# Retention scores from even and odd features in separate tiles, and ternary weights made on VectorE

### What does this kernel compute?

```python
# retention, 8 heads of 128 features, the first 64 of each rotated
Q, K, V = heads(X @ W_Q), heads(X @ W_K), heads(X @ W_V)
Q, K = rope(Q), rope(K)   # pairs (2i, 2i+1): x1*cos - x2*sin, x2*cos + x1*sin
Q, K, V = silu(Q), silu(K), silu(V)
A = einsum('bhqc,bhkc->bhqk', Q, K) * D          # D: decay, 0 above the diagonal
out = (swapaxes(A, -2, -1) @ V).sum(axis=1)      # then group norm, 16 groups of 8

# ternary weights of the last layer, for w_up and w_down (65,536 values each)
alpha = mean(abs(w))
w_t = sign(w) * (abs(w) > 0.5 * alpha)
w_q = w + (w_t - w)
```

### What was edited?

The weights of retention are laid out anew on the host: `q_rot` and `k_rot` hold the even features of all heads in their first 256 columns and the odd ones in the last 256, so that each 128-column product gives 32 features of four heads; the swapped copies are gone. VectorE multiplies the one bank by sine and by cosine and combines halves. Silu is applied once to each full tile. A head's scores are now a 64-row product of the kept features and four 32-row products of the rotated ones (two of even features, two of odd ones, over the two groups of four heads this is 32 products), all accumulating; one signal follows the last. The ternary steps move from GpSimd to VectorE, three instructions for each tile, placed in the first cross attention and before the end of the experts; the absolute values move ahead on ScalarE, the copy of the expert selection (`repeater`) moves behind, and the sum over partitions moves into the first cross attention. The last unit's sums in each cross attention get a bank of their own.

```diff
-RET, NRET = columns(("q_swap", 512), ("q_rot", 512), ("q_kept", 512), ("k_swap", 512), ("k_rot", 512), ("k_kept", 512),
-                    ("v", 1024))
+RET, NRET = columns(("q_rot", 512), ("k_rot", 512), ("q_kept", 512), ("k_kept", 512), ("v", 1024))
...
+        def sums_in(a, u):
+            return bank(1 if u == UNITS[a] - 1 else 7, 2 * S)
...
@@ TensorE: sums
-                    if n:
+                    if 0 < u < units - 1:
                         pe.wait_ge(s["at_log"], n)
...
@@ TensorE: weigh
+                    if n == 1:
+                        pe.wait_ge(s["te_abs"], 2)
+                        one(bank(6, 2 * S + 2)[:, 2 * S:], ones_f[:], wabs[:])
...
@@ TensorE: after cross(0, XATT0)
-            pe.wait_ge(s["te_abs"], 2)
-            one(bank(1, 2), ones_f[:], wabs[:]).then_inc(s["te_sum"], 1)
...
@@ TensorE: retention
-            for kind, first in (("q", 1), ("k", 4)):
-                for b, name in enumerate(("swap", "rot", "kept")):
-                    for p in range(4):
-                        last = one(bank(first + b)[:, p * S:(p + 1) * S], part(ret, RET, f"{kind}_{name}", p * 128, 128),
-                                   hT[:])
-                    last.then_inc(s["re_" + kind], 1)
+            for b, name in ((1, "q_rot"), (6, "k_rot"), (2, "q_kept"), (3, "k_kept")):
+                for p in range(4):
+                    last = one(bank(b)[:, p * S:(p + 1) * S], part(ret, RET, name, p * 128, 128), hT[:])
+                last.then_inc(s["re_" + name], 1)
             one(bank(7), hT[:], part(ret, RET, "v", 0, BANK)).then_inc(s["re_v"], 1)
-            pe.wait_ge(s["re_qrot"], 1)
+            pe.wait_ge(s["re_qrot"], 2)
             one(bank(1), hT[:], part(ret, RET, "v", BANK, BANK)).then_inc(s["re_v"], 1)
 
-            for i, b in enumerate(SCORES):
-                if i < 2:
-                    pe.wait_ge(s["re_qs"], 3 + i)
-                    pe.wait_ge(s["re_ks"], 3 + i)
-                for p in range(2):
-                    h = 2 * (i // 2) + p
-                    last = one(bank(b)[:, p * S:(p + 1) * S], r_heads[i % 2][0][:, h, :], r_heads[i % 2][1][:, h, :])
-                last.then_inc(s["re_a"], 1)
+            def head_scores(h, tile, rows_, i, first):
+                at = h // 4 * S
+                return mm(bank(SCORES + h % 4)[:, at:at + S], tile[0][rows_, i, :], tile[1][rows_, i, :], start=first,
+                          stop=(i >= 2 and tile is r_rot), skip_group_check=True)
+
+            pe.wait_ge(s["re_qks"], 1)
+            pe.wait_ge(s["re_kks"], 1)
+            for h in range(RH):
+                head_scores(h, r_kept, halves[h % 2], h // 2, h < 4)
+            pe.wait_ge(s["re_qrs"], 1)
+            pe.wait_ge(s["re_krs"], 1)
+            for part_ in range(4):
+                for i in range(4):
+                    last = head_scores(4 * (part_ % 2) + i, r_rot, slice(32 * i, 32 * i + 32), part_, False)
+            last.then_inc(s["re_a"], 1)
...
@@ VectorE
+            def ternary(i, name, steps):
+                w = part(ffn, FFN, name)
+                for step in steps:
+                    if step == 0:
+                        dve.wait_ge(s["te_thr"], 1)
+                        V.scalar_tensor_tensor(out=t_gt[i][:], in0=w, scalar=thr[:, i:i + 1], in1=w, op0=ALU.is_gt,
+                                               op1=ALU.subtract).then_inc(s["te_above"], 1)
+                    if step == 1:
+                        dve.wait_ge(s["te_above"], i + 1)
+                        V.scalar_tensor_tensor(out=t_lt[:], in0=w, scalar=thr_n[:, i:i + 1], in1=t_gt[i][:], op0=ALU.is_lt,
+                                               op1=ALU.subtract).then_inc(s["te_below"], 1)
+                    if step == 2:
+                        dve.wait_ge(s["te_below"], i + 1)
+                        V.tensor_tensor(w, w, t_lt[:], ALU.subtract).then_inc(s["te_all" if i else "te_up"], 1)
...
@@ VectorE: normalise
+                    if n == 1:
+                        dve.wait_ge(s["at_weighed"], pair_no(a, 2 * u + 1) + 1)
+                        total = bank(6, 2 * S + 2)[:, 2 * S:]
+                        V.tensor_scalar(thr[:], total, 0.5 / (D * DFF), None, ALU.mult)
+                        V.tensor_scalar(thr_n[:], total, -0.5 / (D * DFF), None, ALU.mult).then_inc(s["te_thr"], 1)
...
@@ VectorE: end of cross
-                for u in range(units - 2, units):
-                    normalise(u)
+                if a == 0:
+                    ternary(0, "up", range(3))
+                normalise(units - 2)
+                if a == 0:
+                    ternary(1, "down", (0,))
+                normalise(units - 1)
...
@@ VectorE: experts, retention
             weighted(3)
+            dve.wait_ge(s["te_up"], 1)
+            ternary(1, "down", (1, 2))
             dve.wait_ge(s["mo_out"], 1)
...
-            for i, (kind, first) in enumerate((("q", 1), ("k", 4))):
-                for n, (t_, b, name) in enumerate(((t_sin, first, "sinA"), (t_cos, first + 1, "cosA"))):
-                    dve.wait_ge(s["re_" + kind], n + 1)
+            even, odd = slice(0, 2 * S), slice(2 * S, 4 * S)
+            for i, (kind, b) in enumerate((("q", 1), ("k", 6))):
+                dve.wait_ge(s[f"re_{kind}_rot"], 1)
+                for t_, name in ((t_sin, "sinA"), (t_cos, "cosA")):
                     mul(split(t_[i][:], 4), split(bank(b), 4), wide(row(name), 4)).then_inc(s[f"re_{kind}rot"], 1)
                 dve.wait_ge(s[f"re_{kind}rot"], 2)
-                add(t_rot[i][:], t_cos[i][:], t_sin[i][:]).then_inc(s[f"re_{kind}sum"], 1)
-            for i, b in enumerate(SCORES):
-                dve.wait_ge(s["re_a"], i + 1)
-                mul(split(r_a[:, 2 * i * S:2 * (i + 1) * S], 2), split(bank(b, 2 * S), 2), wide(row("decay"), 2))\
+                V.tensor_tensor(t_rot[i][:, even], t_cos[i][:, even], t_sin[i][:, odd], ALU.subtract)
+                add(t_rot[i][:, odd], t_cos[i][:, odd], t_sin[i][:, even]).then_inc(s[f"re_{kind}sum"], 1)
+            dve.wait_ge(s["re_a"], 1)
+            for i in range(4):
+                mul(split(r_a[:, 2 * i * S:2 * (i + 1) * S], 2), split(bank(SCORES + i, 2 * S), 2), wide(row("decay"), 2))\
                     .then_inc(s["re_ad"], 1)
...
@@ ScalarE: cross
-                    if a == 0 and u == 1:
-                        repeater()
-                    if a == 0 and u == 2:
+                    if a == 0 and u == 0:
                         absolutes()
                 inverses(units - 1)
+                if a == 0:
+                    repeater()
...
@@ ScalarE: retention
-            for i, (kind, first) in enumerate((("q", 1), ("k", 4))):
-                done = s[f"re_{kind}s"]
-                kept, turned = split(bank(first + 2), 4), split(t_rot[i][:], 4)
-                for signal, n, src, even, odd in ((f"re_{kind}", 3, kept, high, low), (f"re_{kind}sum", 1, turned, low, high)):
-                    act.wait_ge(s[signal], n)
-                    A(r_even[i][even], src[even], ACT.Silu).then_inc(done, 1)
-                    A(r_odd[i][odd], src[odd], ACT.Silu).then_inc(done, 1)
+            for i, (kind, b) in enumerate((("q", 2), ("k", 3))):
+                act.wait_ge(s[f"re_{kind}_kept"], 1)
+                A(r_kept[i][:], split(bank(b), 4), ACT.Silu).then_inc(s[f"re_{kind}ks"], 1)
+
+            def rotated(i, kind):
+                act.wait_ge(s[f"re_{kind}sum"], 1)
+                A(r_rot[i][:], split(t_rot[i][:], 4), ACT.Silu).then_inc(s[f"re_{kind}rs"], 1)
+            ...
+            rotated(0, "q")
+            retained(0, 7)
+            rotated(1, "k")
+            retained(1, 1)
...
@@ GpSimd
-            ternary(0, "up")
             root(RETENTION)
             pool.wait_ge(s["ln_norm"], RETENTION)
             biased(3, "gnb")
-            ternary(1, "down")
```

More of the change, by code:

```diff
@@ L116 @@
     "mo_hw", "mo_out",
-    "re_q", "re_k", "re_v", "re_qrot", "re_krot", "re_qsum", "re_ksum", "re_qs", "re_ks", "re_vs", "re_a", "re_ad",
+    "re_q_rot", "re_k_rot", "re_q_kept", "re_k_kept", "re_v", "re_qrot", "re_krot", "re_qsum", "re_ksum",
+    "re_qks", "re_kks", "re_qrs", "re_krs", "re_vs", "re_a", "re_ad",
     "re_out", "gn_var", "gn_ln", "gn_rstd",
-    "te_abs", "te_sum", "te_thr", "te_gt", "te_lt", "te_up", "te_all", "ff_root", "ff_up", "ff_g", "ff_sq", "ff_ms", "ff_rms", "ff_dn",
+    "te_abs", "te_thr", "te_above", "te_below", "te_up", "te_all", "ff_root", "ff_up", "ff_g", "ff_sq", "ff_ms", "ff_rms", "ff_dn",
     "y_ok",
@@ L218, in build_program @@
         t_cos, t_sin, t_rot = ([cut(2 * n + i) for i in range(2)] for n in range(3))
-        r_even, r_odd = ([cut(2 * n + i).rearrange("p (h t) -> p h t", h=4) for i in range(2)] for n in (3, 4))
-        r_heads = (r_even, r_odd)
-        SCORES = (2, 3, 5, 6)
+        r_rot, r_kept = ([cut(2 * n + i).rearrange("p (h t) -> p h t", h=4) for i in range(2)] for n in (3, 4))
+        SCORES = 2
         r_a, r_v = cut(10, 2), sb("r_v", [S, RH * D])
```

(43 more changed lines are left out.)

### What did one profiled run look like?

One profiled execution on the slowest core, in us unless ns is written; L12 is line 12 of the kernel. 1 busy time (PEld: TensorE's weight loads), 2 busy tenths in 40 slices (PEclk: granted clock), 3 DMA queues, 4 the chain that ended last, 5 costly groups with the idle time before them and its releaser, 6 DMA issues.

```text
span 110.9 us, 2287 instructions; the slowest of 8 cores (108.9 to 110.9 us)
## 1 busy us (share of the span) xinstructions
PE 95.7 (86%) x725; PEld 71.3 (64%) x725; DVE 54.9 (49%) x169; ACT 51.0 (46%) x109; POOL 34.0 (31%) x38
## 2 busy tenths in 40 slices
PE   4962796399999989998999998995999998998990
PEld 1441772398768767865998974982954676574480
DVE  3483048206884711352678632695654397014332
ACT  1304095133448995167975100177930353554080
POOL 0211035200035060039998207983212100401000
PEclk9999579959999999999999999999999999999999
DMA  1899689999999710000000000000000000000000
GB/s 46 135 250 208 207 325 391 353 322 309 308 373 330 307 50 0 6 0 0 0 3 0 0 0 9 0 0 0 0 0 0 6 0 0 0 9 3 0 0 24
DMA packets 2878, 11.02 MB, mean 99 GB/s; under 512 B 442, under 2 KB 1458, under 8 KB 2226
## 3 DMA queue, kind: packets, MB, share of 16 engines
q1 hardware_dynamic: 2722, 10.79, 30.9%
q10 hardware_dynamic: 144, 0.09, 0.3%
HBM read 10.81 MB, written 0.07 MB: 98 GB/s over the span
## 4 chain that ended last, share of the span: by engine, by line
PE 56%; DVE 13%; issue 9%; ACT 7%; DMA 7%; SPq 2%; POOL 1%; POOLq 1%; DVEq 1%; ACTq 0%
PE psum L329 33%; DMA xat_sb<-xat 7%; PE psum L519 3%; PE psum L539 3%; PE psum L638 3%; DVE arena L764 2%; PE psum L548 2%; DVE nmax L885 2%; PE psum L501 2%; PE psum L487 2%; ACT ln_sum L1190 2%; PE psum L705 2%; DVE arena L767 1%; PE psum L349 1%; PE psum L490 1%
## 5 line engine op out<-in xcount | busy, mean ns | idle before, releaser
L329 PE MATMUL psum<-warm_b 128*128 128x512 bf16 (+1 forms) x70 | 18.6, 400 | 1.8 <-DVE warm_b L792 1.5
L329 PEld LDWEIGHTS psum<-warm_b 128*128 128x128 bf16 x70 | 7.0, 105 | 9.0 <-issue 4.6
L1329 POOL TENSOR_TENSOR p_s<-p_c,p_l 128x512 f32<-128x512 f32 x4 | 5.1, 1279 | 20.2 <-ACT p_l L1182 19.0
L1294 POOL TENSOR_TENSOR rstd<-ag,half_n 128x1 f32<-128x1 f32 x6 | 3.3, 552 | 21.6 <-DVE ag L777 17.4
L767 DVE TENSOR_TENSOR o_t<-psum,inverse 128x128 f32<-128x128 f32 x12 | 2.9, 286 | 12.8 <-ACT inverse L1194 12.8
L1103 ACT ACT_TABLE_LOAD x6 | 7.7, 1283 | 2.4 <-DVE v L806 2.3
L329 PE MATMUL psum<-hT,moe_sb 128*128 128x128 f32 (+1 forms) x68 | 8.4, 278 | 0.0
L329 PE MATMUL psum<-hT,xat_sb 128*128 128x128 f32 x48 | 7.5, 327 | 0.8 <-DVE hT L915 0.8
L329 PEld LDWEIGHTS psum<-hT,xat_sb 128*128 128x128 f32 x48 | 7.1, 239 | 1.4 <-issue 1.4
L329 PEld LDWEIGHTS psum<-hT,moe_sb 128*128 128x128 f32 (+1 forms) x68 | 7.8, 189 | 0.1
L885 DVE TENSOR_REDUCE nmax<-psum 128x4 f32<-128x992 f32 x6 | 7.1, 1186 | 0.5 <-PE psum L470 0.5
(11 more groups left out here) (227 smaller groups left out, 212.3 us busy)
## 6 DMA issues: line engine op xcount, KB each, us to landing
xat_sb<-xat SPq DMA_DIRECT2D x4, 512.0 KB, 9.7
ret_sb<-ret SPq DMA_DIRECT2D x1, 2048.0 KB, 26.0
xat_sb<-xat SPq DMA_DIRECT2D x1, 1280.0 KB, 13.2
down_sb<-down SPq DMA_DIRECT2D x1, 1152.0 KB, 20.8
moe_sb<-moe SPq DMA_DIRECT2D x1, 1104.0 KB, 15.2
moe_sb<-moe SPq DMA_DIRECT2D x1, 1024.0 KB, 17.5
rows_sb<-rows SPq DMA_DIRECT2D x1, 632.0 KB, 11.7
ffn_sb<-ffn SPq DMA_DIRECT2D x1, 512.0 KB, 12.0
```

The costliest lines, as they stand in the source:

```text
L329: return mm(out, w, m, start=True, stop=True)
L1294: P.tensor_tensor(rstd[:, 0:1], ag[:, 1:2], half_n[:], ALU.pow).then_inc(s["ln_rstd"], 1)
L1329: P.tensor_tensor(p_s[:], p_c[u % 2][:], p_l[u % 2][:], ALU.add).then_inc(s["at_added"], 1)
```

### How fast was the old version?

| what | value |
|---|---|
| time, median of 3 runs | 112.53 us (112.41 to 112.81) |
| profiled execution: time, span of its slowest core | 112.48 us, 110.9 us |
| spans of the 8 cores | 108.9 to 110.9 us |
| granted clock, mean of each core | 0.951 to 0.998 |
| busy: TensorE products, VectorE, ScalarE, GpSimd | 86%, 49%, 46%, 31% |
| chain that ended last: TensorE, VectorE, issue, ScalarE, DMA | 56%, 13%, 9%, 7%, 7% |

### Did it help?

The edit saved 3.0% of the run time.

The changed kernel takes 109.47 us, median of 4 runs (108.80 to 111.42); the kernel before takes 112.67 us on the same measure (112.53 us over the first three runs). The ratio is 0.9702, 95% interval 0.9605 to 0.9799: faster by 3.0%. Every ratio in this text leaves out executions in which the cores of one die ran longer at a lower granted clock or that took over 1.5% more than the fastest of the same kernel (here 111.42 us after and 119.24 us before), so it can differ from the ratio of the medians.

The account below looks back on a forecast made before the run. Around retention the end was taken to wait on a chain through VectorE, ScalarE and TensorE. From 112.5 us, 1.4 us gained there and 0.2 us upstream gave 110.9 us, range 110.1 to 112.2.

Parts of the forecast that it names:

- That the sums would shrink once GpSimd left: Retention's rotary sums on VectorE: each pair of half-width sums about 0.85 us instead of 1.74 and 1.79 us.
- When the rotated scores can start: Retention: k sum at about 74.3 us, one Silu, rotated scores from about 75.2 us, 2.1 us earlier than 77.29.
- kept products: Retention scores on TensorE: the kept halves, 8 x 0.11 us, hide before the k Silu.
- What the rotated scores cost: Retention scores on TensorE: 32 rotated products of 32 rows take 2.2 us, between 1.8 and 3.5 us by overlap.
- products in four row groups overlap: Rotated score products: 1.8 us if four overlap fully, 3.5 us if only two do; 2.2 us taken.
- The output behind the scores: End of retention: four VectorE products at 0.44 us, to 79.3 us; last output pair ends at 79.9 us.
- the forecast gain of 1.4 us: Retention as a whole: last output pair ends at 79.9 us against 81.3 us before, 1.4 us gained.
- Ahead of retention: Upstream of retention: 0.2 us gained in the first cross attention; moved absolute sums and ternary steps absorbed by slack or idle stretches.
- The threshold product: Tail of the first cross attention: the product, up to 0.28 us ahead of the next keys, leaves, gaining 0.2 us.
- The moved absolute sums: Upstream of retention: they may push one exponential by 0.5 us, which slack was expected to absorb.
- VectorE's ternary steps: On VectorE: they fit idle stretches before the inverses and before the experts' last product.

Follow-up runs that it names:

- With the gap filled: New retention with ternary work still on GpSimd, plus 7 constant 512-column products where TensorE idled before the rotated Silu; 114.32 us, ratio 1.0016 to the kernel before.
- the three kernels with only retention changed: New retention, ternary work on GpSimd: as such (115.66 us), with GpSimd's second tile held back (113.46 us), with constant products in TensorE's idle time (114.32 us).

### Why the forecast had the right direction and half the size

**The main cause of the 3.0%** is GpSimd and VectorE no longer working beside each other during the rotary sums, together with a retention layer that can use what that frees. Between VectorE's copy of retention's transposed input (called hT) and the first group sum, the kernel took 13.25 us before and 11.07 us after: 2.18 of the 3.2 us between the medians. Moving the ternary work alone gave 12.33 us; the new retention alone, with the ternary work beside it, 13.01 us; the new retention with GpSimd's second ternary tile merely held back until the sums were done, 11.07 us, although the work was still GpSimd's. So 0.92 + 0.24 us apart became 2.18 us together. The reason is which engine is last. With the old retention and GpSimd out of the way, VectorE's sum of k is ready 0.6 us before ScalarE, busy with half-height Silus of the kept features, takes it up; with the new retention and GpSimd in the way, ScalarE waits 2.04 us for VectorE. Each half of the change removed one of two limits that lay behind each other. The new retention has both fewer projections (16 products instead of 24) and fewer Silus of q and k (4 instead of 8); which of the two freed ScalarE was not separated.

**That the sums would shrink once GpSimd left: right.** A pair of half sums was forecast at about 0.85 us and took 0.76 us, where a full sum had taken 1.74 and 1.79 us. Each full sum had started just behind a GpSimd instruction and ended 0.55 us after that one had ended. The Trainium skill, page "SBUF — State Buffer", section "Who interferes with whom", says that a VectorE instruction with two SBUF inputs contends with a GpSimd instruction that reads SBUF, and that one with at most one SBUF input, outside the two-port modes, does not. The traces agree: the half sums have both inputs in SBUF and grew from 0.42 to 1.50 us beside GpSimd, while the products with sine and cosine, which read PSUM and SBUF, took 0.69 us with GpSimd's work beside them and 0.69 us without.

**When the rotated scores can start: the time was right by luck.** The forecast had the Silu of the rotated k last, the score products of the kept features done before it, and the rotated products 7.0 us after hT. The Silu ended 6.6 us after hT (73.39 against 66.78 us), earlier than forecast, and the rotated weight loads are first seen at 73.8 us, 7.0 us after hT. In between TensorE was still at the kept products, which it had begun at 72.67 us, behind the value projections (70.86 to 72.74 us). So the kept products did not hide before the Silu: the loads came 0.4 us behind its end, against 0.11 us (76.64 to 76.75 us) with the new retention alone, where TensorE was idle. A Silu 0.4 us earlier and kept products 0.4 us in the way cancelled, and in the changed kernel it is TensorE that sets when the scores end.

**What the rotated scores cost: this step failed.** The forecast counted 32 products of 32 rows and took 2.2 us for them. There are 16: eight heads, even and odd. From the first rotated weight load (73.8 us) to the end of the scores (74.98 us on the chain of waits) they took 1.2 us, 1.0 us less than the term in the sum. The price of one was close, 0.07 us forecast and 0.075 us measured; the count was double. That products in four row groups overlap was right: with neighbours put into the same row group and bank the same stretch took 1.61 us longer. The Trainium skill, page "TensorE: Matmul & The Clock Gate", Part 3, states that small products placed in different tiles of the array run concurrently; this experiment agrees, in that separating the neighbours is worth 0.10 us a product, though their banks were separated with their row groups.

**The output behind the scores: a little too cheap.** Behind the scores VectorE's four decay products and TensorE's eight output products were put at about 2.35 us; they took 2.6 us (75.08 to 77.67 us), because the eight output products follow one another on TensorE for 2.02 us from 75.65 us, rather than waiting for the decay products. The two terms, 1.0 us less and 0.25 us more, turn the forecast gain of 1.4 us into 2.15 us, against 2.18 us measured.

**Ahead of retention: right.** The threshold product leaving the tail of the first cross attention was put at 0.2 us and measured at 0.22 us (4.84 to 4.62 us), and moving only the ternary work gave the same 4.62 us. The moved absolute sums cost nothing on the path: on cores whose granted clock stayed at 1.00 the first cross attention took 24.07 or 24.08 us before and 24.00 to 24.02 us after. VectorE's ternary steps, 0.69 to 0.76 us each, fell into idle stretches, and experts took 14.67 us in both.

**What the range missed.** The stretches that can be compared core by core add up to 2.5 us, which from 112.53 us makes 110.1 us, the lower edge of the range. The median lies 0.6 us under it. What could be seen to differ by that much is the start of the program and how long TensorE's clock is low in the first cross attention (24.0 or about 25.6 us for the same work, in either kernel). No run ties it to the change, and none excludes a part of it: eight profiled executions, with the smaller and the larger weight load mixed, show the first hT at 19.3 to 20.2 us on average over the cores in no order of bytes. With a measurement interval of 108.1 to 110.3 us (0.9605 and 0.9799 of 112.53 us), the 110.1 us from the stretches fits the timed result too. With zeros added to the weights, so that as many bytes were loaded as before, the changed kernel's ratio was 0.9796 (0.9661 to 0.9931), which is 2.3 us. The range had been drawn too tight on that side, by the miscounted products above all.

### What carries over to other kernels?

When two engines slow each other, look for the next limit behind the one that you remove: here each half of the change looked weak alone (0.92 and 0.24 us) and the pair gave 2.18 us. An engine off the critical path can lengthen the instructions that are on it, so compare the duration of one instruction with and without a neighbour before moving work, and consider delaying the neighbour: with the new retention that alone recovered the whole stretch, and it lost 1.4 us behind it because GpSimd's work was delayed into other such instructions. When a forecast step comes out at its number, look whether the engine named was really the last one. Count instructions of a loop in the diff, not in the description of the layout, before pricing them.

### What did the runs show of the hardware?

- A VectorE sum of 256 columns with both inputs in SBUF takes 0.42 us alone and 1.50 to 1.52 us when it starts up to 0.12 us behind a GpSimd instruction that reads SBUF; it ends 0.29 us after that one. A product of 128 columns with both inputs in SBUF went from 0.28 to 1.09 us beside a GpSimd instruction, ending 0.14 us after it. A VectorE reduction from SBUF, with one input, kept its time beside GpSimd.
- Order of small products: 16 products of 32 rows and 128 columns in four row groups and four banks took about 1.2 us; with neighbours in the same row group and bank, 1.6 us more.
- With retention changed alone, cores 0 to 3 went to a granted clock of 0.81 inside retention, three of them while TensorE was still busy. Cores 0, 1 and 3 went on to 0.50 (1.2 GHz) in or after idle time of TensorE around the rotated scores, and cores 5 and 6 fell from 1.00 to 0.50 there; core 2 stayed at 0.81. These six took 13.6 to 15.7 us instead of 13.01 us. The changed kernel with more bytes loaded had two cores fall to 0.81 in retention without idle time. With the gap filled, none fell in the one profile taken, on another chip. The cause isn't settled.
- The second cross attention took 13.95 us, at a granted clock of 1.00, in every profile of a kernel with only one half of the change and 14.24 to 14.31 us in those before and after and in those derived from the latter. In the kernel after, 0.41 us of "issue" stand ahead of a VectorE product there, on the chain, which the kernel with only the ternary work moved doesn't have. The stretch behind it, to the feed-forward's hT, took 3.58 or 3.59 us in the three kernels with only retention changed, against 3.32 us before and 3.23 us after. No run was made on the cause of either.
